# Three barrier-separated stages of a float32 transformer block made into one program in a hand-drawn memory map

## What was changed

The three blocks become one: one program per engine, with semaphores alone between the stages. SBUF and PSUM tensors are no longer allocated per block but placed once, at fixed offsets, and MLP tensors lie where attention tensors were. In particular:

- The conditioning columns for attention come from 32 small matmuls (128 rows x 4 columns), with the bias added as columns. The store to `ada_b` and the loads from it are gone.
- The lead-in has 22 steps with tables of its own. The eight tiles of sequence 0 are turned in four banks of the scores' PSUM, moved through two buffers (`h_full`, `o_out`), and normalised and turned ahead of their moves. Nine Q, K and V products stand before step 0 (twelve before), in two PSUM banks by turns; the other three V tiles go into steps 4 to 6.
- The row sums are moved out of PSUM by ScalarE, and the reciprocal of the last half group goes the compact way through HBM, as the others do.
- In the last steps of attention, after the last Q/K unit, the projection weights are split, chunk 0's heads and x are loaded, split and given their bias, and all of the first MLP weight and part of the second are loaded. After the last step come chunk 0's projection, norm and turn, with the last row sums between them.
- Weight splits inside chunk 0 run three (first weight) and two (second weight) slices ahead of their use.

```diff
@@ -80,22 +80,25 @@
 SECOND_HALF = [k_of(0, 1, 3), q_of(0, 1, 3), v_of(4, 2), v_of(5, 2), k_of(1, 1, 3), v_of(6, 2), q_of(1, 1, 3),
                k_of(2, 1, 3), v_of(7, 2), q_of(2, 1, 3), k_of(3, 1, 3), q_of(3, 1, 3)]
-START = -18
-PLAN = placed(-14, 0, [v_of(0, 1), v_of(1, 1), v_of(2, 1), k_of(0, 0, 1), q_of(0, 0, 1), v_of(3, 1), v_of(4, 1),
-                       k_of(0, 1, 1), q_of(0, 1, 1), v_of(5, 1), v_of(6, 1), v_of(7, 1)])
-PLAN += placed(1, 0, [k_of(1, 0, 2), q_of(1, 0, 2), k_of(1, 1, 2), k_of(2, 0, 2), q_of(2, 0, 2), q_of(1, 1, 2),
-                      k_of(3, 0, 2), q_of(3, 0, 2), k_of(2, 1, 2), q_of(2, 1, 2), k_of(3, 1, 2), q_of(3, 1, 2)])
-PLAN += placed(25, 1, [v_of(0, 2), v_of(1, 2), k_of(0, 0, 2), q_of(0, 0, 2), k_of(1, 0, 2), v_of(2, 2), q_of(1, 0, 2), k_of(2, 0, 2),
-                       q_of(2, 0, 2), v_of(3, 2), k_of(3, 0, 3), q_of(3, 0, 3), k_of(0, 1, 2), q_of(0, 1, 2), v_of(4, 2), v_of(5, 2),
+START = -22
+PLAN = [p for step, seq in ((-11, [v_of(0, 1)]), (-10, [v_of(1, 1)]), (-9, [k_of(0, 0, 1)]), (-8, [q_of(0, 0, 1)]),
+                            (-7, [v_of(2, 1)]), (-6, [v_of(3, 1)]), (-5, [k_of(0, 1, 1)]), (-4, [q_of(0, 1, 1)]), (-3, [v_of(4, 1)]))
+        for p in placed(step, 0, seq)]
+FIRST_PRODUCTS = len(PLAN)
+PLAN += placed(0, 0, [k_of(1, 0, 2), q_of(1, 0, 2), v_of(5, 1), v_of(6, 1), v_of(7, 1), k_of(1, 1, 2), k_of(2, 0, 2), q_of(2, 0, 2),
+                      q_of(1, 1, 2), k_of(3, 0, 2), q_of(3, 0, 2), k_of(2, 1, 2), q_of(2, 1, 2), k_of(3, 1, 2), q_of(3, 1, 2)])
+PLAN += placed(27, 1, [v_of(0, 2), v_of(1, 2), k_of(0, 0, 2), q_of(0, 0, 2), k_of(1, 0, 2), v_of(2, 2), q_of(1, 0, 2), k_of(2, 0, 2),
+                       q_of(2, 0, 2), v_of(3, 2), k_of(3, 0, 2), q_of(3, 0, 2), k_of(0, 1, 2), q_of(0, 1, 2), v_of(4, 2), v_of(5, 2),
                        k_of(1, 1, 3), v_of(6, 2), q_of(1, 1, 3), k_of(2, 1, 2), v_of(7, 2), q_of(2, 1, 3), k_of(3, 1, 3), q_of(3, 1, 3)])
 for b in range(2, B):
     PLAN += placed(BSTEPS * b - 48, b, first_half(2, 3) + SECOND_HALF)
-FILL = {step + i: (kind, b, g, x, i, steps) for step, steps, b, kind, g, x in PLAN for i in range(steps)}
+FILL = {step + i: (p, kind, b, g, x, i, steps) for p, (step, steps, b, kind, g, x) in enumerate(PLAN) for i in range(steps)}
 UNIT = [(b, g, kind, x) for _, _, b, kind, g, x in PLAN if kind != "v"]
 UNIT_END = [step + steps - 1 for step, steps, _, kind, _, _ in PLAN if kind != "v"]
 VTILE = [(b, x) for _, _, b, kind, _, x in PLAN if kind == "v"]
 VOUT = {step + steps: n for n, (step, steps) in enumerate((s, c) for s, c, _, kind, _, _ in PLAN if kind == "v")}
+NUMBER = [sum(1 for q in PLAN[:p] if (q[3] == "v") == (PLAN[p][3] == "v")) for p in range(len(PLAN))]
 ROWS, COMPACT, INVERT, INVERTED, SPREAD, OUT = 1, 2, 5, 5, 6, 8
...
@@ -105,14 +108,22 @@
 ROWS_AT, COMPACT_AT, INVERT_AT, INVERTED_AT, SPREAD_AT, OUT_AT = (at_row(x) for x in (ROWS, COMPACT, INVERT, INVERTED, SPREAD, OUT))
-OUT_AT[AFTER + 1] = NC * NG - 1
-TURN = list(range(-17, -9)) + [15, 19, 21, 23, 27, 35, 39, 45]
+STAT = [-22 + t for t in range(NT - 1)] + [-11]
+NORM = [-21 + t for t in range(NT - 1)] + [-10]
+TURN = [-21 + t for t in range(CT)] + [-14 + t for t in range(CT - 1)] + [-10] + [19, 21, 23, 27, 31, 35, 39, 45]
+HOUT = [-14 + t for t in range(NT)]
 for b in range(2, B):
     TURN += [BSTEPS * b - 78 + 8 * t for t in range(NT)]
-TURN_AT = {step: n for n, step in enumerate(TURN)}
-STAT_AT, HOUT_AT, SPLIT_AT = ({step + after: n for step, n in TURN_AT.items()} for after in (-1, 1, 2))
-MOD_AT = {TURN[NT * b - 1] + 2: b for b in range(1, B)}
+STAT += [step - 1 for step in TURN[NT:]]
+NORM += TURN[NT:]
+HOUT += [step + 1 for step in TURN[NT:]]
+SPLIT = HOUT[:NT] + [step + 1 for step in HOUT[NT:]]
+STAT_AT, NORM_AT, TURN_AT, HOUT_AT, SPLIT_AT = ({step: n for n, step in enumerate(table)} for table in (STAT, NORM, TURN, HOUT, SPLIT))
+XLOAD_AT = {step + 1: n + XS for n, step in enumerate(TURN) if n + XS < B * NT}
+SPLIT_W = {"act": {-21: 0, -20: 1, -19: 2}, "dve": {-19: 0, -17: 1, -15: 2}}
+MOD_MM, GAINS, MOD_MADE = -19, -17, -15
+ADA_MM, ADA_MADE, ADA_STORED = -2, -1, 0
 RAW_AT = {step + 1: n for n, step in enumerate(UNIT_END)}
 SUM_AT = {}
@@ -130,6 +141,16 @@
     at = first + NT * (half + 1) + (-1 if kind == "k" else 3)
     STACK_LOAD.setdefault(max(step + 1, at), []).append(n)
+TAIL = max(FIN_AT) + 1
+PRODUCT_OF_UNIT = [p for p, x in enumerate(PLAN) if x[3] != "v"]
+PRODUCT_OF_V = [p for p, x in enumerate(PLAN) if x[3] == "v"]
+LOADED = 4
+WP_LOAD, WP_HIGH, WP_LOW = 194, {200 + 2 * k: k for k in range(KT)}, {201 + 2 * k: k for k in range(KT)}
+HEADS_HIGH, HEADS_LOW, X_BIASED = ({TAIL + after + 2 * t: t for t in range(CT)} for after in (5, 6, 14))
+SCALE = TAIL + 9
+W1_LOAD = {TAIL + 3 + 8 * i: i for i in range(NM // LOADED)}
+W2_LOAD = {AFTER - 11: 0, AFTER - 7: 1}
 def used_before(n):
...
+    def sync(sp, load_x):
+        def load_gain(n):
+            g = ("g1", "g2", "gq", "gk")[n]
+            sp.dma_start(gains[:, n:n + 1], dram[g].rearrange("(a n) -> a n", a=1).broadcast_to([P, 1])).then_inc(gain_in[n], 16)
+        def load_wada(n):
+            sp.dma_start(wada[:, n, :, :], dram["wadaT"][:, n * CH:(n + 1) * CH].rearrange("(k p) n -> p k n", p=P)).then_inc(wada_in[n], 16)
+        sp.dma_start(cT[:], dram["cT"].rearrange("(k p) b -> p k b", p=P)).then_inc(c_in, 16)
+        load_x(0)
+        load_gain(0)
+        load_wada(0)
+        load_x(1)
+        load_wada(1)
+        load_x(2)
+        sp.dma_start(bada[:], dram["badaT"]).then_inc(bias_in, 16)
+        for n in range(1, 4):
+            load_gain(n)
...
+    def tensor(pe):
+        pe.wait_ge(silu_c, 1)
+        for j in range(2 * KT):
+            if j % KT == 0:
+                pe.wait_ge(wada_in[j // KT], 16)
+            for k in range(KT):
+                mm = nc.tensor.matmul(aux[:, j * B:(j + 1) * B], wada[:, j // KT, k, j % KT * P:(j % KT + 1) * P], silu[:, k, :],
+                                      start=(k == 0), stop=(k == KT - 1))
+        mm.then_inc(mod_mm, 1)
...
+    def vector_mod(dve):
+        dve.wait_ge(bias_in, 16)
+        dve.wait_ge(mod_mm, 1)
+        made = aux[:, 0:2 * KT * B].rearrange("p (j b) -> p b j", b=B)
+        for b in range(B):
+            nc.vector.tensor_tensor(mod[:, b, :], made[:, b, :], bada[:], ALU.add).then_inc(mod_ready, 1)
+        dve.wait_ge(mod_ready, B)
+        nc.vector.tensor_scalar(scale1[:].rearrange("p (b k) -> p b k", b=B), mod[:, :, KT:2 * KT], 1.0, None, ALU.add).then_inc(mod_ready, 1)
+        dve.wait_ge(mod_ready, B + 1)
...
+    def bank_of_turn(n):
+        return scores[n % CT // 2][:, n % 2, :] if n < NT else aux
+    def buffer_of_turn(n):
+        return h_full if n >= NT or n % 2 == 0 else o_out[:].rearrange("p (k n) -> p k n", k=KT)
+    def bank_of_product(p):
+        return pv[0] if p < FIRST_PRODUCTS and p % 2 == 1 else gemm
...
+        def turn(n):
+            pe.wait_ge(x_normed, n + 1)
+            if n >= NT:
+                aux_free()
+            elif n >= CT:
+                pe.wait_ge(h_moved, n - CT + 1)
+            bank = bank_of_turn(n)
+            for k in range(KT):
+                mm = nc.tensor.transpose(bank[:, k * P:(k + 1) * P], xt[n % XS][:, k * P:(k + 1) * P], small["ident"][:])
+            mm.then_inc(turned, 1)
+            issued["turns"] += 1
...
+        def bank_free(p):
+            earlier = p - 2 if p < FIRST_PRODUCTS else p - 1
+            if p == FIRST_PRODUCTS:
+                earlier = p - 1 if (p - 1) % 2 == 0 else p - 2
+            if earlier >= 0:
+                pe.wait_ge(v_moved if PLAN[earlier][3] == "v" else raw_done, NUMBER[earlier] + 1)
...
+        setup["tensor_first"](pe)
+        for L in range(START, AFTER):
+            if L >= 0:
+                qk(L, 0)
+            fill(L, 0)
+            if L >= 0:
+                qk(L, 1)
+            if L in ROWS_AT:
+                row_sums(ROWS_AT[L])
+            fill(L, 1)
+            if L in SUM_AT:
+                sum_squares(SUM_AT[L])
+            if L in TURN_AT:
+                turn(TURN_AT[L])
+            if L == NT:
+                pe.wait_ge(ada_made, NA_LATER)
+            if L > 0:
+                weigh(L - 1)
+            if L == MOD_MM:
+                setup["tensor"](pe)
+            if L == ADA_MM:
                 for k in range(KT):
...
+                    for i, r in enumerate(ada_rows):
+                        if k == 0:
+                            pe.wait_ge(ada_w_in[i], 16)
+                        mm = nc.tensor.matmul(pv[1][r, :], silu[:, k, :], ada_w[i][:, k, :], start=(k == 0), stop=(k == KT - 1))
                 mm.then_inc(ada_mm, 1)
...
+        def h_out(n):
+            b = n // NT
+            bank = bank_of_turn(n)
+            dve.wait_ge(turned, n + 1)
+            if n >= NT:
+                dve.wait_ge(lo_done, n)
+            elif n >= 2:
+                dve.wait_ge(lo_done, n - 1)
+            for k in range(KT):
```

(230 more changed lines are left out.)

1786 lines of the change are left out of this document (801 added, 985 removed).

## What the kernel has to compute

```python
ada = silu(c) @ Wada.T + bada                       # c: (4, 512), Wada: (3072, 512)
shift_msa, scale_msa, gate_msa, shift_mlp, scale_mlp, gate_mlp = split(ada, 6, axis=-1)
h = rmsnorm(x, g1, D) * (1 + scale_msa[:, None, :]) + shift_msa[:, None, :]
q, k, v = heads_of(h @ Wqkv.T + bqkv)               # (4, 16, 1024, 32) each
q = rmsnorm(q, gq, 32) * 32 ** -0.5
k = rmsnorm(k, gk, 32)
o = softmax(q @ k^T) @ v
o = heads_joined(o) @ Wproj.T + bproj
x = x + gate_msa[:, None, :] * o
h = rmsnorm(x, g2, D) * (1 + scale_mlp[:, None, :]) + shift_mlp[:, None, :]
h = gelu_tanh(h @ Wfc1.T + bfc1) @ Wfc2.T + bfc2
return x + gate_mlp[:, None, :] * h
```

## Where the time went without the edit

| | before |
|---|---|
| median of 3 runs | 1863.95 us (1860.57 to 1865.57) |
| profiled execution, its own time | 1864.95 us |
| span of the profile | 1863.2 us |
| PE busy (TensorE matmul) | 1760.5 us, 94% |
| DVE (VectorE) | 1101.3 us, 59% |
| ACT (ScalarE) | 921.3 us, 49% |
| POOL (GpSimd) | 363.3 us, 19% |
| TensorE clock, mean over the span | 0.978 of full |
| DMA | 176.69 MB, mean 95 GB/s |

### One profiled run, no edit

One profiled execution on the slowest core, in us unless ns is written; L12 is line 12 of the kernel. 1 busy time (PEld: TensorE's weight loads), 2 busy tenths in 40 slices (PEclk: granted clock), 3 DMA queues, 4 the chain that ended last, 5 costly groups with the idle time before them and its releaser, 6 DMA issues. The chain is left out here.

```text
span 1863.2 us, 23267 instructions
## 1 busy us (share of the span) xinstructions
PE 1760.5 (94%) x8368; PEld 1139.4 (61%) x8368; DVE 1101.3 (59%) x1343; ACT 921.3 (49%) x1110; POOL 363.3 (19%) x296
## 2 busy tenths in 40 slices
PE   3899899999999999999995799999999999999998
PEld 1555454555555555544231577888888787878786
DVE  4578878888898888878785654223232414232311
ACT  2277577777777777777885432222121222122221
POOL 1100100010110110000000432324241424233331
PEclk7999999999999999999997799999999999999999
DMA  5555535556555555454563331202020201001000
GB/s 184 153 146 142 138 107 139 137 138 157 132 132 144 135 144 128 126 133 137 132 134 103 116 102 40 63 6 62 17 62 17 62 17 51 28 30 44 6 29 23
DMA packets 137611, 176.69 MB, mean 95 GB/s; under 512 B 33668, under 2 KB 58244, under 8 KB 137528
## 3 DMA queue, kind: packets, MB, share of 16 engines
q1 hardware_dynamic: 122472, 158.79, 32.1%
q10 hardware_dynamic: 15056, 16.81, 2.8%
HBM read 124.63 MB, written 50.92 MB: 94 GB/s over the span
## 5 line engine op out<-in xcount | busy, mean ns | idle before, releaser
L616 ACT ACTIVATE probs<-scores,shift 128x1024 f32<-128x1024 f32 x512 | 549.7, 1115 | 195.6 <-PE scores L456 191.8
L681 DVE TENSOR_TENSOR sums<-sums,probs 128x2048 f32<-128x2048 f32 x192 | 444.5, 2315 | 45.0 <-ACT probs L616 40.7
L456 PE MATMUL scores<-q_stack,k_stack 128*128 128x512 f32 x1024 | 345.7, 423 | 6.6 <-ACT probs L616 6.5
L456 PEld LDWEIGHTS scores<-q_stack,k_stack 128*128 128x128 f32 x1024 | 169.6, 188 | 254.4 <-ACT probs L616 133.3
L1148 PE MATMUL acc<-w_hi,act_parts 128*128 128x512 f32 x1024 | 317.4, 391 | 0.0
L469 PE MATMUL pv<-probs,v 128*32 128x512 f32 x2048 | 274.3, 608 | 0.4 <-ACT probs L616 0.4
L1111 POOL TENSOR_TENSOR act_parts<-act_full,act_parts 128x512 fp32r<-128x512 f32 x128 | 169.6, 1325 | 501.7 <-ACT act_parts L1062 501.0
L1055 ACT ACTIVATE act_full<-up,f_bias 128x512 f32<-128x512 f32 x128 | 88.3, 690 | 337.7 <-PE up L1165 317.0
L1148 PEld LDWEIGHTS acc<-w_hi,act_parts 128*128 128x128 f32 x1024 | 190.7, 188 | 38.6
L1165 PE MATMUL up<-z_hi,w_hi 128*128 128x512 f32 x512 | 201.5, 394 | 5.1 <-POOL z_lo L1098 5.1
L1165 PE MATMUL up<-z_lo,w_hi 128*128 128x512 f32 x512 | 200.3, 391 | 0.0
(11 more groups left out here) (134 smaller groups left out, 2092.9 us busy)
## 6 DMA issues: line engine op xcount, KB each, us to landing
parts_scratch<-parts SPq DMA_DIRECT2D x64, 512.0 KB, 3.1
k_stack<-parts_scratch SPq DMA_DIRECT2D x128, 256.0 KB, 4.9
q_stack<-parts_scratch SPq DMA_DIRECT2D x128, 256.0 KB, 5.1
xt<-in_x SPq DMA_DIRECT2D x32, 256.0 KB, 2.9
heads_out<-o_out SPq DMA_DIRECT2D x32, 256.0 KB, 4.7
out<-result SPq DMA_DIRECT2D x32, 256.0 KB, 2.0
inverse<-inverse_scratch SPq DMA_DIRECT2D x124, 64.0 KB, 2.0
heads<-heads_out SPq DMA_DIRECT2D x30, 256.0 KB, 3.3
```

Of the source, the lines that this page charges most:

```text
L456: mm = nc.tensor.matmul(scores[p][:, i, :], k_stack[s][:, h, j * P:(j + 1) * P], q_stack[half][:, h, :], start=True, stop=True)
L616: nc.scalar.activation(probs[L % RING][:, 2 * p:2 * p + 2, :], scores[p][:], ACT.Exp, bias=small["shift"][:]).then_inc(exp_done, 1)
L681: nc.vector.tensor_tensor(sums[:], a[:], probs[l % RING][:], ALU.add).then_inc(added, 1)
```

## On the chip

Run time stayed within half a per cent, down by 0.21%.

| | before | after |
|---|---|---|
| median | 1863.29 us (8 runs, 1860.57 to 1865.83) | 1858.37 us (8 runs, 1857.13 to 1862.06) |
| ratio | | 0.9979, 95% interval 0.9969 to 0.9989 |
| span of the profile | 1863.2 us | 1856.6 us |
| TensorE clock, mean | 0.978 | 0.989 |

The kernel became 4.9 us faster, where 43 had been forecast, and the time lies outside the range given. The first view is the timeline of the kernel after, for the lead-in; it answers to the earlier trace rows. The store to `ada_b` is gone.

A forecast was written before the change was run, and what follows sets the result against it. TensorE was taken as the limit in attention and the MLP's chunks, with gains only where it starves: 1864 - 20 (lead-in, net) - 27 (tail) + 4 (added splits and arriving weights) = 1821 us, range 1803 to 1840.

The forecast's parts named there:

- What bounds the kernel: Attention and the MLP's chunks: TensorE is the limit, and the change adds and removes almost nothing there.
- The seam: From attention's last product to the first MLP matmul: 51 us shrink to some 24, so 27 us gained.
- The moved V products: Three V products move into attention, where TensorE has no room: 8 us back.
- the term of 28 us: Start of the kernel: columns at about 24 us, eight tiles by about 45, step 0 near 66, 28 us earlier.
- the term of 4 us: Attention's last steps and chunk 0: added splits on three engines and arriving weights give perhaps 4 us back.
- weights arriving during chunk 0: MLP chunk 0: arriving weights, counted together with added splits in attention's last steps, give perhaps 4 us back.

## Afterwards

### Why the prediction was wrong

The prediction said 1821 us: 20 gained in the lead-in, 27 at the seam between attention and MLP, 4 given back. The measured 1858.37 us is faster, as forecast, but by 4.9 us. The main cause is that the gain at the seam between attention and the MLP, 27.0 us as forecast, was mostly paid for in attention's last steps (15.3 us), where the loads moved there held up a small round trip through HBM, while the lead-in gained nothing: 4.3 us at step 0 against 7.0 us of products moved behind it.

**What bounds the kernel: right.** The prediction held that TensorE is the limit in attention and in the chunks, and that nothing changes there. Steps 48 to 208 took 579.5 us before and 579.3 after; everything from the last slice of chunk 0 on, 710.2 and 710.8.

**The seam: right in size, in part by luck.** Forecast were 24 us from attention's last product to the first of the MLP, from 51; the trace has 1018.42 to 1042.77 us, 24.4. Step 255 to the first GELU fell from 59.1 to 32.1 us. The forecast added TensorE's products and row sums (13 us) and one tile's chain (about 10). In the trace the chain that ended last runs over VectorE from the first tile on: its gating of the four tiles began at 1022.59, 1026.59, 1030.43 and 1033.98 us, with weight splits between.

**The moved V products: right.** Forecast were 8 us back; steps 0 to 48, which hold some other moved products too, grew by 7.0.

**The lead-in: wrong, the term of 28 us, which measured 4.3.** The prediction had the conditioning columns at 24 us, eight tiles of h by 45 and step 0 at 66. They came at 42.2, 63.7 (the last tile's split) and 89.6. The chain that ended last shows how the columns came so late (start, length, what):

```profile
3.98 11.43 DMA xt<-in_x
...
18.70 13.45 PE aux L251 x64
32.14 0.97 PE scores L510 x4
33.13 4.81 DMA xt<-in_x
...
39.97 2.28 DVE wq_lo L287
42.25 0.31 DVE mod L295 x4
```

The prediction gave no term to the small products (128 rows x 4 columns) that make the columns, nor to the order of the engines' programs. The products took 13.65 us, and they could begin only at 18.5: the turn of x tile 2 stands ahead of them, and that tile took 11.4 us to land. VectorE's program cost the rest. In it the statistics of x tile 6 stood ahead of the columns. That tile could only be loaded once tile 3 was turned, and the turn stood behind the small products on TensorE; its load was issued after the 4 MB of the later conditioning weights. With tile 6 taken behind the columns and nothing else altered, the columns were made at 32.3 us and the kernel took 1852.96 us, 5.4 less. The Trainium skill, TensorE: Matmul & The Clock Gate, section LDWEIGHTS (loading the stationary operand), says that the time of a weight load goes by the weights' columns; the trace agrees: loads of 128x32 took 0.11 us on average in attention and those of 128x128 0.19, and each of the 64 of 128x128 for the small products took 0.33 us, as long as those of the first large products behind them, although its matmul streams 4 columns.

The second part of the miss lies behind the columns. From there to step 0 the prediction allowed 42 us and the kernel took 47.4. The same chain, further on:

```profile
58.91 2.72 PE pv L532 x12
...
80.34 3.54 PE pv L585 x32
83.88 4.79 issue
88.67 0.79 PE scores L462 x2
```

The first Q was ready in PSUM at 61.6 us and back from HBM, stacked, only when TensorE could go on at 88.67, the last 4.8 us with no work for TensorE; the last load of the stack had taken 9.4 us to land, against a median of 4.9 over the kernel. So an earlier h buys less than its own lead: with tile 6 behind the columns, 9.9 us at the first tile became 5.7 at step 0, as TensorE still met tile 6's turn ahead of its first product and waited 4.26 us for it.

**The cost in attention's last steps: wrong, the term of 4 us, which measured 15.3 there.** The prediction saw added work on three engines and not the queue. Each eight steps the row sums make a round trip through HBM, and VectorE's scaling of the output, the next sums, the row-sum products and with them the scores stand behind it. Here that trip meets 1 MB of heads, 1 MB of x and 1 MB of weights. The timeline of the kernel before, with the wait of VectorE in brackets:

```profile
897.83 1.73 SPq L403 DMA_DIRECT2D inverse<-inverse_scratch  x4
...
901.11 0.69 DVE L697 TENSOR_TENSOR o_out<-pv,inverse 128x512 f32<-128x512 f32 x1 [1.19 <-DMA inverse<-inverse_scratch]
```

and of the kernel after:

```profile
895.89 0.47 SPq L400 DMA_DIRECT2D inverse_scratch<-compact  x1
...
898.30 2.04 SPq L919 DMA_DIRECT2D y<-heads_out  x4
...
901.40 2.73 SPq L405 DMA_DIRECT2D inverse<-inverse_scratch  x4
901.45 0.99 ACTq L992 DMA_DIRECT2D w_raw<-in_wfc1T  x2
...
910.80 0.69 DVE L715 TENSOR_TENSOR o_out<-pv,inverse 128x512 f32<-128x512 f32 x1 [8.26 <-DMA inverse<-inverse_scratch]
...
913.75 1.94 PE L492 MATMUL aux<-sums,ones 128*32 128x512 f32 x8 [9.77 <-DVE sums L705]
```

The load of the inverse sums was issued 5.5 us behind its store, because SyncE issues four loads of heads, a bias and the gate between them, and landed 5.8 to 7.9 us later, against a median of 2.1 in all of attention's end. VectorE waited 8.26 us and TensorE 9.77. With all of the moved loads behind the last step, the load was issued 2.5 us behind its store and landed in 1.9 to 2.3, and VectorE did not wait. So 3.0 us of this delay are the issues ahead and up to 5.6 the slower landing. With the weights' loads alone put behind the last step the landing took 4.9 to 5.3 us and VectorE waited 5.5; with heads and x alone put there the load went out 2.5 us behind its store and landed in 2.0 to 2.1, just as the weights' loads began. This is one way in which the shares hang together: the issues ahead of the load push it into the weights' burst. The Trainium skill, DMA: Bandwidth & Descriptors, section Queues, rings and completion order, has each DMA engine take a queue's descriptors in its order and go round the queues that have work. The trace agrees with both: the heads' loads, ahead on the same queue, landed by 905.0 us and the inverse sums behind them from 907.2 on, and the weights' loads on ScalarE's queue added up to 2.6 us to that landing (7.9 against 5.3).

With all of the moved loads and splits but those of the projection weights put behind the last step, steps 208 to 255 took 117.7 us, so those are the whole loss and more. With the loads of heads and x and their splits alone put behind, 128.0; with the weights' loads alone, 131.1; with the splits alone, 132.2. The rival cause, engine time of the splits, is real but the smallest of the three taken out alone: 3.5 us. Where GpSimd worked, VectorE's additions of the sums took 2.64 us on average from 918 to 956 us instead of 2.29. The Trainium skill, GPSIMD Engine Reference, section Specifications, says that GpSimd shares its SBUF interfaces with VectorE, in contention with VectorE instructions that have two SBUF inputs; those additions have two, and the trace agrees: from 905 to 1000 us they took 2.43 us on average, and 2.29 with the splits of the heads and the bias of x put behind the last step.

Better times for the same loads did not help: with them spread in small pieces the steps took 138.1 us, the first stop gone and two new ones of 7.1 and 9.3 us behind it. How the 18 us divide among the loads over all 47 steps stays open, as the shares do not add (4.6 and 7.7 alone, 18.0 together), and whether the load of the inverse sums ahead of the heads', or on another queue, would be enough was not tried. The load of chunk 0's columns, 4 KB in single numbers, landed 13.3 us after its issue; whether it alone holds up its queue was not tried either.

**The end of chunk 0: not foreseen as a place.** The prediction put "weights arriving during chunk 0" into its 4 us. Of the chunk's 16 slices of the hidden width the first twelve were 3.9 us shorter, and the next three 5.7 longer: VectorE's last weight split waited 6.2 us for ScalarE and kept the addition that makes the next chunk's last tile behind it, until 1131.19 us. With the second weight split one slice further ahead that addition ran at 1124.47 us, the stretch took 22.3 us again and the kernel 1853.63 us.

In sum: the forecast of -43 and the -6.8 of the stages differ by 36 us. Of these 23.7 are the time of step 0 (28 less 4.3), less 1.0 for the V products; 11.3 are attention's last steps (15.3 against the whole allowance of 4), and 1.8 and 0.6 chunk 0 and what follows, less 0.2 in the middle of attention.

### What to carry to other kernels

Engines that idle at a seam can be filled from the stage before, and an estimate of that from the seam's own rows held here; what it costs must be read from the stage that takes the work in, above all from its DMA queue: which small round trip ends a wait there, how much slack it has, and what will stand ahead of it. Where a program has no barriers, the order inside each engine's program is the barrier: one operation that waits for a late load holds up all that stands behind it, so put what others wait for ahead of it. A lead taken at the head of a chain is worth no more than what the next fixed order lets through, so follow it to the first instruction of the bound engine before counting it.

### What the runs showed of the hardware

- A product with 4 columns is not small: two passes in 0.43 us (32 products, 64 records, in 13.65 us), as long as one matmul of 128x512 in the slow stretch behind them (0.43 us apart) and nearly twice one in the fast (0.23). Their weight loads took 0.33 us, as in that slow stretch; in the fast one they take 0.19.
- With the DMA engines busy all the time (share 1.03, 254 GB/s from 900 to 920 us) a 64 KB load took 5.8 to 7.9 us to land, where the median of attention's end is 2.1; with the loads spread (share 1.01 from 920 to 930 us) an 8 KB store took 7.5 us, where the median is 2.6.
- A stop costs more than its length. After TensorE's wait of 9.77 us the granted clock was 0.50 from 914 to 918 us (0.74 over 900 to 920), and the eight row-sum matmuls took 1.94 us; at the seam, at the higher level, the same eight took 1.06. With heads and x put behind the last step, where the waits were of about 2 us, a window still has 0.91; with all the moved work out it was 1.00 from 900 to 920 us.
- In the lead-in of the kernel after, the windows give a granted clock of 1.00 from 40 to 60 us, yet the first matmuls of 128x512 there stand 0.43 us apart until 51.2 us and 0.23 us after. In the kernel before, such matmuls stand 0.43 us apart where the window gives 0.50 (41 to 43 us) and 0.23 apart where it gives 1.00 (44 to 46 us). So the spacing of matmuls of one size is the better sign here, and the windows of 1.00 ahead of 51 us, and with them the mean of 0.989, are too high.
